# Four weight products between two attention stages, two heads at a time, woven with the end of the first stage

**Profiler page.** One profiled execution on the slowest core, in us unless ns is written; L12 is line 12 of the kernel. 1 busy time (PEld: TensorE's weight loads), 2 busy tenths in 40 slices (PEclk: granted clock), 3 DMA queues, 4 the chain that ended last, 5 costly groups with the idle time before them and its releaser, 6 DMA issues.

```text
span 513.3 us, 10641 instructions
## 1 busy us (share of the span) xinstructions
PE 467.2 (91%) x3372; PEld 357.3 (70%) x3373; DVE 334.2 (65%) x933; ACT 288.6 (56%) x880; POOL 96.3 (19%) x102
## 2 busy tenths in 40 slices
PE   5989999999998999799999999999843999999991
PEld 5457788788876577567777776777632788888871
DVE  3858777777777204487658658747666677878760
ACT  3157776876667227567547647646322657575740
POOL 3811211121111000000000000000022245454432
PEclk9999999999999979899999999999955999999996
DMA  8960000000000002980000000002210032323231
GB/s 312 349 267 3 1 1 3 3 1 1 1 1 1 1 0 77 429 356 1 2 21 1 1 20 1 1 20 106 88 34 21 22 51 51 51 51 51 51 43 20
DMA packets 10101, 32.34 MB, mean 63 GB/s; under 512 B 1392, under 2 KB 6896, under 8 KB 8320
## 3 DMA queue, kind: packets, MB, share of 16 engines
q1 hardware_dynamic: 6224, 26.59, 13.6%
q0 software_dynamic: 3840, 5.25, 6.2%
HBM read 26.85 MB, written 4.98 MB: 62 GB/s over the span
## 4 chain that ended last, share of the span: by engine, by line
PE 82%; DVE 7%; ACT 4%; DMA 3%; issue 2%; POOL 0%; SPq 0%; POOLq 0%; ACTq 0%; DVEq 0%
PE bank L583 11%; PE bank L325 9%; PE bank L490 7%; PE bank L464 7%; PE bank L512 6%; PE bank L603 6%; PE bank L476 6%; PE bank L342 6%; PE bank L502 5%; PE bank L370 2%; PE bank L311 2%; PE bank L312 2%; PE bank L592 2%; DMA out<-y_sb,put_row 1%; PE bank L288 1%
## 5 line engine op out<-in xcount | busy, mean ns | idle before, releaser
L1088 ACT ACTIVATE cp<-bank,s_neg 128x256 f32<-128x256 f32 x128 | 58.9, 472 | 37.0 <-DVE s_neg L774 36.8
L917 DVE TENSOR_TENSOR w_part<-moe_w,w_part 128x1024 fp32r<-128x1024 f32 x40 | 48.8, 1221 | 23.8 <-ACT w_part L1134 23.8
L583 PE MATMUL bank<-w_part,xgT 128*128 128x512 f32 x240 | 61.8, 407 | 0.9 <-DVE xgT L931 0.9
L1029 ACT ACTIVATE cp<-bank,s_neg 128x128 f32<-128x128 f32 (+1 forms) x128 | 52.1, 423 | 2.4 <-DVE s_neg L735 2.3
L583 PEld LDWEIGHTS bank<-w_part,xgT 128*128 128x128 f32 x240 | 44.8, 193 | 10.3 <-DVE xgT L931 1.3
L1134 ACT CAST w_part<-moe_w 128x1024 fp32r x40 | 41.6, 1042 | 14.5 <-issue 12.7
L774 DVE TENSOR_REDUCE s_neg<-bank 128x2 f32<-128x512 f32 x64 | 41.2, 686 | 12.7 <-PE bank L490 10.6
L1219 POOL TENSOR_TENSOR q_sb<-q_sb,work 128x256 f32<-128x256 f32 x34 | 24.7, 726 | 114.4 <-DVE work L714 114.4
L490 PE MATMUL bank<-kvT,q_sb 64*128 64x256 f32 x256 | 37.1, 409 | 4.2 <-ACT cp L1088 4.2
L464 PE MATMUL bank<-xnT,xn 128*128 128x256 f32 x136 | 39.0, 412 | 0.9 <-ACT xn L1057 0.9
L1236 POOL CAST vals<-gw 128x16 bf16<-128x16 f32 x3 | 0.8, 272 | 207.3 <-DVE gw L848 207.2
(11 more groups left out here) (174 smaller groups left out, 974.9 us busy)
## 6 DMA issues: line engine op xcount, KB each, us to landing
moe_w<-in_moe SPq DMA_DIRECT2D x8, 1536.0 KB, 14.2
wq<-in_wq SPq DMA_DIRECT2D x1, 2048.0 KB, 18.1
woT<-in_woT SPq DMA_DIRECT2D x1, 2048.0 KB, 23.1
x_sb<-in_x SPq DMA_DIRECT2D x1, 1024.0 KB, 5.0
cp<-in_wq_rot SPq DMA_DIRECT2D x1, 1024.0 KB, 8.6
wkcq_a<-in_wkcq_a SPq DMA_DIRECT2D x1, 1024.0 KB, 11.6
out<-x_sb SPq DMA_DIRECT2D x4, 256.0 KB, 2.2
xn_dram<-xn SPq DMA_DIRECT2D x4, 256.0 KB, 3.2
```

Source lines behind the costliest of these rows:

```text
L583: mm = nc.tensor.matmul(bank[5 * j + i][:, :], xgT[:, px, k, :], w_part[:, j, pw, cols], start=k == n == 0, stop=k == KC - 1 and n == 2)
L917: nc.vector.tensor_tensor(w_part[:, j, 1, cols], moe_w[:, bass.ds(e, 1), cols].rearrange("p a n -> p (a n)"), w_part[:, j, 0, cols].bitcas ...
L1029: mm = nc.scalar.activation(p_sb[:, p % 4, i, blk], bank[2 * (p % 2) + i][:, blk], ACT.Exp, bias=s_neg[:, p, k:k + 1], accum_out=s_sum[:, ...
L1088: mm = nc.scalar.activation(cp[:, p % 4, i, q * N:(q + 1) * N], bank[i][:, q * N:(q + 1) * N], ACT.Exp, bias=s_neg[:, p, k:k + 1], accum_o ...
```

**Timings so far.**

| what | value |
|---|---|
| median of 3 runs | 518.87 us (513.23 to 524.09) |
| the profiled execution's own time | 515.16 us |
| its span in the trace | 513.3 us |
| granted TensorE clock, mean | 0.956 |
| PE busy | 467.2 us (91%) |
| DVE busy | 334.2 us (65%) |
| ACT busy | 288.6 us (56%) |
| PE in the chain that ended last | 82% |

**Task.**

```python
x = x + attn(layernorm(x))                        # self attention
# cross attention, h = layernorm(x):
q_hk  = (h @ Wq.T).reshape(b, s, H, K)            # H=16, K=128
q_big = einsum('bshk,hkq->bshq', q_hk, w_kc_q)    # q: 192
q_r   = einsum('bshq,hqr->bhsr', q_big, W_qr)     # r: 64
k_r   = einsum('bld,hdr->bhlr', kv_rope, W_kr)    # d: 64
attn  = softmax(einsum('bhsr,bhlr->bhsl', q_r, k_r))
ctx_c = einsum('bhsl,bld->bhsd', attn, kv_rope)
out   = einsum('bhsd,hkd->bshk', ctx_c, w_kc_kv).reshape(b, s, H*K) @ Wo.T
x = x + out
x = x + routed_moe(layernorm(x))                  # 8 experts, top 2
```

**Patch.** u, v and the loads of their weights are laid out for two heads at a time: the heads of a pair take the two column halves (u, a, f) or the two row halves (v) of the TensorE array, in the second part of u both. The products are placed between the last steps of self attention and after them, copies out are shared by VectorE and ScalarE, and LN2 is done for six tiles of rows before the last output of self attention and for two after it. ScalarE's Sqrt and Exp tables are loaded by operations of their own. The padding queries of both stages are left out, and the last batch stands outside VectorE's, ScalarE's and GpSimd's loops. The expert weights are all loaded after the first half of a and the last half of f, rather than seven after the seam and one at cross attention's end.

```diff
-            sp.wait_ge(s["fold_out"], 18)
-            for e in range(1, E):
+            sp.wait_ge(s["fa_mm"], 4)
+            sp.wait_ge(s["ff_mm"], 4)
+            for e in range(E):
...
-                if b == B - 1:
-                    sp.wait_ge(s["cs_mm"], B * H)
-                    sp.wait_ge(s["cq_out"], B * HP + 2)
-                    sp.dma_start(moe_w[:, 0, :], a["moe"][:, 0, :]).then_inc(s["expert_in"], 16)
...
-                if issue:
+                if issue and g + 2 < B * HP:
...
-            def fold_u(heads):
-
-                for h in heads:
-                    dst = bank[(h // 4 + 6) % 8][0:64, h % 4 * P:(h % 4 + 1) * P]
-                    nc.tensor.matmul(dst, wqr_a[:, h, :], wkcq_a[:, h, :], start=True, stop=False)
-                    mm = nc.tensor.matmul(dst, wqr_b[:, h, :], wkcq_b[:, h, :], start=False, stop=True)
-                    if h % 4 == 3:
-                        mm.then_inc(s["fold_mm"], 1)
-
+            sides = [(i, slice(64 * i, 64 * i + 64)) for i in range(2)]
+
+            def fold_u(n):
+
+                for pair in range(4 * n, 4 * n + 4):
+                    for i, rows in sides:
+                        nc.tensor.matmul(bank[6 + n][rows, pair % 4 * P:(pair % 4 + 1) * P], wqr_a[:, 2 * pair + i, :],
+                                         wkcq_a[:, 2 * pair + i, :], start=pair % 4 == 0, stop=False, tile_position=(0, 64 * i))
+                for pair in range(4 * n, 4 * n + 4):
+                    for i, rows in sides:
+                        mm = nc.tensor.matmul(bank[6 + n][rows, pair % 4 * P:(pair % 4 + 1) * P], wqr_b[rows, pair, :],
+                                              wkcq_b[rows, pair, :], start=False, stop=pair % 4 == 3, tile_position=(64 * i, 64 * i))
+                mm.then_inc(s["fu_mm"], 1)
+
+            def fold_pairs(pairs, banks, weight, moving, sem):
+                for n, pair in enumerate(pairs):
+                    for i, rows in sides:
+                        mm = nc.tensor.matmul(bank[banks[n // 2]][rows, n % 2 * D:(n % 2 + 1) * D], weight(pair, i), moving[:, 2 * pair + i, :],
+                                              start=True, stop=True, tile_position=(0, 64 * i))
+                    if n % 2 == 1:
+                        mm.then_inc(s[sem], 1)
 
             pe.wait_ge(s["fold_in"], 128)
-            for p in range(4):
-                if p == 1:
-                    pe.wait_ge(s["q_abs"], B * HP + 2)
-                    pe.wait_ge(s["q_rot_mul"], B * HP + 2)
-                if p > 0:
-                    fold_u((range(0, 3), range(3, 5), range(5, 8))[p - 1])
-                self_step(B, p, False)
-            fold_u(range(8, H))
-
-            for h in range(H):
-                if h % 4 == 0:
-                    pe.wait_ge(s["fold_out"], h // 4 + 1)
-                mm = nc.tensor.matmul(bank[4 + 2 * (h // 8)][:, h % 8 * DC:(h % 8 + 1) * DC], u_f[:, h * P:(h + 1) * P],
-                                      wkrT[:, h, :], start=True, stop=True)
-                if h % 8 == 7:
-                    mm.then_inc(s["fold_mm"], 1)
-
-            for h in range(H):
-                if h % 8 == 0:
-                    pe.wait_ge(s["fold_out"], 5 + h // 8)
-                pair, j = h // 2, h % 2 * DC
-                mm = nc.tensor.matmul(bank[pair // 2][j:j + DC, pair % 2 * D:(pair % 2 + 1) * D], v_f[:, h * DC:(h + 1) * DC],
-                                      wq[:, h, :], start=True, stop=True, tile_position=(0, j))
-                if h % 4 == 3:
-                    mm.then_inc(s["fold_mm"], 1)
-
+            pe.wait_ge(s["q_rot_mul"], B * HP)
+            fold_u(0)
+            self_step(B, 0, False)
+            pe.wait_ge(s["q_abs"], B * HP)
+            fold_u(1)
+            self_step(B, 1, False)
+            self_step(B, 2, False)
+            for pair in range(HP):
+                if pair % 4 == 0:
+                    pe.wait_ge(s["fu_out"], pair // 4 + 1)
+                for i, rows in sides:
+                    mm = nc.tensor.matmul(bank[i][:, pair * DC:(pair + 1) * DC], u_f[rows, pair, :], wkrT[rows, pair, :],
+                                          start=True, stop=True, tile_position=(64 * i, 0))
+                    if pair == HP - 1:
+                        mm.then_inc(s["fv_mm"], 1)
+            of_wkckv = lambda pair, i: wkckv[:, 2 * pair + i, :]
+            of_v = lambda pair, i: v_f[:, i, pair, :]
+            fold_pairs(range(0, 4), (2, 3), of_wkckv, woT, "ff_mm")
+            self_step(B, 3, False)
+            pe.wait_ge(s["fv_out"], 2)
+            fold_pairs(range(0, 4), (6, 7), of_v, wq, "fa_mm")
+            fold_pairs(range(4, 8), (0, 1), of_wkckv, woT, "ff_mm")
+
+            pe.wait_ge(s["ctx_rope"], 2)
+            for half, dst, of in ((0, 4, ("p_out", 2 * B * HP)), (1, 2, ("ff_out", 1))):
+                pe.wait_ge(s[of[0]], of[1])
+                for t in range(4 * half, 4 * half + 4):
+                    mm = nc.tensor.transpose(bank[dst][:, t % 4 * P:(t % 4 + 1) * P],
+                                             kv2[:, t, :, :].rearrange("p a n -> p (a n)"), ident)
+                mm.then_inc(s["kvt_mm"], 1)
+            pe.wait_ge(s["ff_out"], 2)
             pe.wait_ge(s["x2_out"], B)
-            for h in range(H):
-                pair, j = h // 2, h % 2 * DC
-                mm = nc.tensor.matmul(bank[4 + pair // 2][j:j + DC, pair % 2 * D:(pair % 2 + 1) * D], wkckv[:, h, :],
-                                      woT[:, h, :], start=True, stop=True, tile_position=(0, j))
-                if h % 4 == 3:
-                    mm.then_inc(s["fold_mm"], 1)
-
-            pe.wait_ge(s["fold_out"], 10)
-            pe.wait_ge(s["ctx_rope"], 2)
-            for t in range(NT):
-                nc.tensor.transpose(bank[t // 4][:, t % 4 * P:(t % 4 + 1) * P],
-                                    kv2[:, t, :, :].rearrange("p a n -> p (a n)"), ident).then_inc(s["kvt_mm"], 1)
-            pe.wait_ge(s["fold_out"], 14)
-            transpose_rows(1, 4)
-
-            for pair in range(HP):
-                if pair == 4:
+            fold_pairs(range(4, 8), (3, 5), of_v, wq, "fa_mm")
+
+            pe.wait_ge(s["fa_out"], 2)
+            pe.wait_ge(s["ff_out"], 4)
+            transpose_rows(1, (6, 7, 0, 1))
+
+            for n, dst in enumerate((4, 2, 3, 5)):
+                if n == 0:
                     pe.wait_ge(s["kvt_out"], 2)
-                for k in range(KC):
-                    c = pair % 2 * KC + k
-                    mm = nc.tensor.transpose(bank[(pair // 2 + 2) % 4][:, c * P:(c + 1) * P], aT_f[:, pair, k * P:(k + 1) * P], ident)
-                if pair % 2 == 1:
-                    mm.then_inc(s["fold_mm"], 1)
+                if n == 2:
+                    pe.wait_ge(s["fa_out"], 4)
+                for c in range(4):
+                    mm = nc.tensor.transpose(bank[dst][:, c * P:(c + 1) * P],
+                                             aT_f[:, 2 * n + c // 2, c % 2 * P:(c % 2 + 1) * P], ident)
+                mm.then_inc(s["fat_mm"], 1)
             pe.wait_ge(s["xt_out"], 8)
-            pe.wait_ge(s["fold_out"], 18)
-
+            pe.wait_ge(s["fat_out"], 4)
...
+                    if g + 2 < B * HP:
+                        cross_queries((p + 2) % HP, b * N if p < 6 else b * N + N, g + 2)
...
-            with dve.Fori(1, B) as b:
+            with dve.Fori(1, B - 1) as b:
                 for p in range(HP):
                     self_step(b, p, True)
-            for p in range(4):
-                self_step(B, p, False)
-
+            for p in range(HP):
+                self_step(B - 1, p, True)
+
+            def fold_out(dst, src, mms, count, outs):
+                dve.wait_ge(s[mms], count)
+                nc.vector.tensor_copy(dst, src).then_inc(s[outs], 1)
+
+            self_step(B, 0, False)
+            for n in range(2):
+                fold_out(u_f[:, 4 * n:4 * n + 4, :], bank[6 + n][:, :].rearrange("p (h n) -> p h n", h=4), "fu_mm", n + 1, "fu_out")
+            layer_norm_stats(0, 6)
+            fold_out(v_f[:, 0, :, :], bank[0][:, :].rearrange("p (h n) -> p h n", h=HP), "fv_mm", 1, "fv_out")
+            layer_norm_inverse(0, 6)
+            layer_norm_rows(0, 4)
+            self_step(B, 3, False)
             dve.wait_ge(s["x2_out"], B)
-            layer_norm_scale()
-            layer_norm_rows()
-
-            rows_out(1, 4)
+            layer_norm_stats(6, 2)
+            layer_norm_inverse(6, 2)
+            layer_norm_rows(4, 4)
+            fold_out(kvT[:, 512:], bank[2][:, :], "kvt_mm", 2, "kvt_out")
+            rows_out(1, (6, 7, 0, 1))
+            a_out = lambda n: a_w[:, :, 2 * n:2 * n + 2, :]
+            a_in = lambda n: bank[(4, 2, 3, 5)[n]][:, :].rearrange("p (a k n) -> p k a n", a=2, k=KC)
+            for n in (1, 3):
+                fold_out(a_out(n), a_in(n), "fat_mm", n + 1, "fat_out")
...
+            def fold_out(dst, src, mms, count, outs):
+                act.wait_ge(s[mms], count)
```

(156 more changed lines are left out.)

**Outcome.** Change in run time: -2.8%.

The changed kernel takes 501.96 us (median of 4 runs, 500.19 to 503.13), the kernel before 517.54 (4 runs, 513.23 to 524.09). The ratio is 0.9723, 95% interval 0.9648 to 0.9799: faster by 2.8%. The two profiled executions have spans of 513.3 and 501.3 us, 12.0 us apart. Ratios compare undisturbed executions alone, so a median can lie higher than its ratio says.

A forecast was written before the change was run, and what follows sets the result against it. The prediction took TensorE to set the time at the 39.3 us seam between self and cross attention. Its terms, 8.0 + 3.3 + 2.2 + 1.5 + 1.3 + 1.0 - 2 = 15.3 us saved, gave 503.6 us, range 498 to 510.

The forecast's parts named there:

- u, forecast to save 8.0 us: First weight product at the seam, 32 matmuls taking 11.5 us: run two heads at a time, 8.0 us saved.
- the forecast of 3.5 us for u: First product's expected new time: 64 records at 0.054 us each for 128 columns make 3.5 us.
- v, forecast to save 3.3: Second weight product at the seam: 4.97 us falls to about 1.7 if its 32 records keep 0.054 us, 3.3 saved.
- The pace assumed, 0.054 us a record: Half of 0.108 us per 256-column record, taken from the product already run two heads at a time.
- The clock, forecast to give 2.2 us back in a: Third product, 5.62 us, was slow at 1.2 GHz; denser work keeps the clock up, reaching the fourth's 3.45: 2.2 saved.
- sparse small products: At the seam, the stated reason the clock stood at 1.2 GHz (granted 0.50 from 185 to 190 us) in the third product.
- Filled waits +1.5: TensorE's 1.74 us wait on self attention's last softmax, filled with the first products, gives 1.5 us.
- new waits -2: New waits on single banks and on three table loads cost about 2 us.
- LN2 in two parts and copies on two engines only keep up: At the seam, these two edits were given no saving of their own in the sum.
- Padding queries, forecast 1.3 us in self attention: Self attention's padding queries, twice six matmuls of 256 columns at 0.108 us, are 1.3 us saved.
- For cross attention 1.0 was forecast: Padding queries there, 0.98 us each, stand beside a scores and softmax loop of nearly equal length: 1.0 us for both.

**Why the prediction was right in its sum, and wrong in some of its terms.**

The forecast was 503.6 us, in a range of 498 to 510; it took 501.96. The change touches the four weight products between the two attention stages, called u, v, a and f in their order. The main cause of the measured 2.8% is that u and v cost TensorE 6.0 us instead of 16.5. With them alone done two heads at a time, all else as before, the kernel took 504.85 us against 515.58 of the kernel before in the same comparison (ratio 0.9755, interval 0.9672 to 0.9838), and the stretch between the last self attention scores and the first cross queries shrank from 40.45 to 30.43 us. With the whole change it is 27.29. All the rest together (the products woven into self attention, LN2 in two parts, no padding) moved the ratio only from 0.9755 to 0.9723, which is not clear of noise; its worth is seen in that stretch.

- u, forecast to save 8.0 us: it saved 7.4 (11.5 to 4.1). The size was nearly right, the cause only in part. The forecast put it all down to two heads running side by side. But 28 of the 32 changes between two tile shapes went too: grouping the matmuls by shape, heads still one by one, took u from 11.5 to 8.4 us. At 0.14 us each, 28 changes are 3.9 us; side by side, 32 records fewer in a row at 0.11, is 3.5. The four changes that are left, 0.6 us, are what the forecast of 3.5 us for u lacked.
- v, forecast to save 3.3, all by its form: it saved 3.0 (4.97 to 1.93), but in part by the clock, which in the kernel before fell inside v, from 184.4 us on. With the same tiles and the two sides one after the other, and the clock at 1.00 throughout, v took 3.3 us. So 1.4 us come from working side by side, and the other 1.6 mostly from the clock, which the forecast counted only in a. The pace assumed, 0.054 us a record, came out at 0.060. One side after the other is 0.10 us for a record of only 64 columns, nearly as much as one of 128 columns in u: short matmuls in one tile don't get shorter with their columns here. The weight load (PEld) was busy for all of the microsecond from 183 to 184 us in the kernel before, so it may set that pace; no run varied it.
- The clock, forecast to give 2.2 us back in a: a and f together went from 9.1 to 7.4 us, 1.7. With u and v in pairs alone, the clock stayed at 1.00 and a took 3.67 us instead of 5.62. Three kernels did u and v one head at a time (the one before, the one with u grouped by shape, the one without padding), and in all three the clock fell inside v; in the kernels with tiles for two heads it did not, even with v's sides one after the other. What exactly brings it down was not isolated, so the forecast's "sparse small products" stays a guess.
- Filled waits +1.5 and new waits -2, together -0.5 us: TensorE's idle time in that stretch went from 1.74 + 0.71 + 0.93 = 3.4 us to 0.71 + 0.71 + 0.57 + 0.87 = 2.9, a gain of 0.5. This step was too dark by 1 us, and it undersold the weave: with the last four steps of self attention in a row and the products behind them, the stretch is 4.2 us longer, of which 1.3 is a fall of the clock that stands behind 1.6 us of idle TensorE.
- "LN2 in two parts and copies on two engines only keep up" missed for LN2: in one part it makes the stretch 1.6 us longer, since ScalarE's square root, and the copies queued behind it, come 1.8 us later.
- Padding queries, forecast 1.3 us in self attention: about 0.7 of it fell in the stretch; the other 0.7, ahead of it, can't be seen, as that time differs by up to 1.7 us between kernels with the same code up to there. For cross attention 1.0 was forecast, as the softmax loop was thought to stand beside it, and 1.5 us were won. The five kernels without padding need 187.3 us in the mean from the first cross query to the first gather, the three with it 189.6. Where the clock was down equally long there (3.4 us), the two without it needed 187.2 and 186.6 us: 2.7 less in the mean, more than the whole 2.0 us of matmuls that went. The changed kernel's clock was down for 6.8 us. That term was too small, by more than the 1.5 shows.
- In sum the stretch won 7.4 + 3.0 + 1.7 + 0.5 + 0.7 = 13.3 us by its parts, 13.2 as measured. 2.3 us were given back in the expert stage, about 1 of it by the clock and the rest unexplained, so that the profiled executions differ by 12.0 us and the medians by 15.6; the interval of the ratio holds both. That the forecast of 15.3 us comes so near the 15.6 is partly luck: errors of both signs met in the sum, and nothing in it stood for the expert stage.

**What to carry to other kernels.**

Where small matmuls alternate between two tile shapes, group them by shape, and place independent ones in different tiles next to each other; here the two were worth nearly the same, 3.9 and 3.5 us of u. Fill the waits on a softmax's tail with independent products: the idle time is one price, the clock that falls behind it a second. Work that looks useless may pay only once something else takes its place: with the padding left out alone, the stretch between the attention stages grew by 1.4 us, cross attention won 2.6, and the whole kernel showed no clear difference (ratio 0.9951, 0.9883 to 1.0019).

**What the runs showed of the hardware.**

- A change between a 128 x 64 and a 64 x 64 tile costs 0.14 us (2, 4, 6 and 8 records in a row took 0.36, 0.58, 0.80 and 1.02 us). A record of 64 columns in one tile took 0.10 us, nearly the 0.11 of one of 128 columns.
- The clock fell to 1.2 GHz while TensorE was counted busy all the time (busy 1.00 of each microsecond from 183 to 186 us, granted 1.00, 0.71 and 0.50, in v's old form), and also right after 2 us in which it was busy for 0.52. By the page TensorE: Matmul & The Clock Gate, part 1, of the Trainium skill the clock follows how busy the engine was shortly before; the second case agrees, and the first shows that the profile's busy share alone does not tell it.
- Behind the first cross scores the clock fell in seven of the eight kernels, for 3.4 us (before) to 6.8 us (after), worked out from the granted clock by stretches, and in one not at all, that with LN2 in one part, whose code there is that of the changed kernel. These two differ by 2.1 us in that stage, more than the 1.6 us that LN2 costs in the stage before; the time of the whole kernel could not have shown LN2's share, the marks in the trace did.
